# Self-attention weights multiplied by their reciprocal sums before the transposition

## The diff under test

GpSimd gets a new turn n1 for each of the 8 groups: it multiplies the 4 exponential tiles (128x512) by the reciprocals of their sums, ahead of the transposition, which now waits for it. The reciprocals are taken by group (8 turns r1 in place of 2). The turns rp1 and R1, and two 128x128 transpositions in each PV1, are gone; the turn O1, the multiplication on VectorE, becomes a copy out of PSUM on ScalarE. The exponentials have 3 buffers in place of 2. All orders of turns are new, in the opening and closing too, and the input x of the second batch is loaded earlier.

```diff
-        es1 = room(2, 512)
+        es1 = room(3, 512)
...
-            ("x", 0),
+            ("x", 0), ("x", 1),
...
-            ("x", 1),
...
-                if name[0:4] == "rp1_":
-
-                    if b or k:
-                        pool.wait_ge(dense_written, dense.at("PV1_0", b) if k else dense.at("PV1_1", b - 1))
+                if name[0:3] == "n1_":
                     pool.wait_ge(rs1_ready.sem, rs1_ready.at(b, k + 1))
-                    g.tensor_copy(rrep1[:, :, :].rearrange("p t (h d) -> p t h d", h=HPT),
-                                  rs1[:, :, HPT * k:HPT * (k + 1), :].broadcast_to([P, NT, HPT, D])).then_inc(rrep1_ready.sem, 1)
+                    e, h = es1[:, (SELF_GROUPS * b + k) % 3, :].rearrange("p (w h m) -> p w h m", w=NT, h=2), 2 * k
+                    g.tensor_tensor(e, e, rs1[:, :, h:h + 2, :].broadcast_to([P, NT, 2, P]), ALU.mult).then_inc(p1_ready.sem, 1)
...
                 if name[0:3] == "e1_":
                     if b:
-                        act.wait_ge(rs1_ready.sem, rs1_ready.at(b - 1, g // 4 + 1))
+                        act.wait_ge(rs1_ready.sem, rs1_ready.at(b - 1, g + 1))
                     act.wait_ge(max1_ready.sem, max1_ready.at(b, g + 1))
-                    if b or g >= 2:
-                        act.wait_ge(dense_written, dense.at(f"T1_{(g - 2) % SELF_GROUPS}", b if g >= 2 else b - 1))
+                    if b or g >= 3:
+                        act.wait_ge(dense_written, dense.at(f"T1_{(g - 3) % SELF_GROUPS}", b if g >= 3 else b - 1))
...
-                if name[0:3] == "R1_":
-                    if b or g:
-                        act.wait_ge(oT1_ready.sem, oT1_ready.at(b, g))
+                if name[0:3] == "O1_":
                     act.wait_ge(dense_written, dense.at(f"PV1_{g}", b))
-                    A(rT1[:, :], dense_bank(f"PV1_{g}", b)[:, T:2 * T], ACT.Copy).then_inc(rT1_ready.sem, 1)
+                    A(oT1[:, g, :], dense_bank(f"PV1_{g}", b)[:, 0:T], ACT.Copy).then_inc(oT1_ready.sem, 1)
...
                 if name[0:3] == "r1_":
                     if b:
-                        dve.wait_ge(rrep1_ready.sem, rrep1_ready.at(b - 1, g + 1))
-                    dve.wait_ge(exp1_ready.sem, exp1_ready.at(b, 16 * g + 16))
-                    v.reciprocal(rs1[:, :, HPT * g:HPT * (g + 1), 0], ssum1[:, :, HPT * g:HPT * (g + 1), 0]).then_inc(rs1_ready.sem, 1)
-                if name[0:3] == "O1_":
-                    bank = dense_bank(f"PV1_{g}", b)
-                    dve.wait_ge(rT1_ready.sem, rT1_ready.at(b, g + 1))
-                    v.tensor_tensor(oT1[:, g, :], bank[:, 0:T], rT1[:, :], ALU.mult).then_inc(oT1_ready.sem, 1)
+                        dve.wait_ge(p1_ready.sem, p1_ready.at(b - 1, g + 1))
+                    dve.wait_ge(exp1_ready.sem, exp1_ready.at(b, 4 * g + 4))
+                    v.reciprocal(rs1[:, :, 2 * g:2 * g + 2, 0], ssum1[:, :, 2 * g:2 * g + 2, 0]).then_inc(rs1_ready.sem, 1)
...
                     if name[1] == "1":
-                        pe.wait_ge(exp1_ready.sem, exp1_ready.at(b, 4 * g + 4))
-                        src = es1[:, g % 2, :]
+                        pe.wait_ge(p1_ready.sem, p1_ready.at(b, g + 1))
+                        src = es1[:, (SELF_GROUPS * b + g) % 3, :]
...
-                                mm(bank[32 * j:32 * j + 32, w * P:(w + 1) * P], va1[:, w, 4 * g + j, u * D:u * D + 2 * D],
-                                   et1[:, j, (2 * w + u) * P:(2 * w + u + 1) * P], u, 2)
-                    pe.wait_ge(rrep1_ready.sem, rrep1_ready.at(b, g + 1))
-                    for w in range(NT):
-                        last = nc.tensor.transpose(bank[:, T + w * P:T + (w + 1) * P], rrep1[:, w, :], ident[:, :])
+                                last = mm(bank[32 * j:32 * j + 32, w * P:(w + 1) * P], va1[:, w, 4 * g + j, u * D:u * D + 2 * D],
+                                          et1[:, j, (2 * w + u) * P:(2 * w + u + 1) * P], u, 2)
```

More of the change, by code:

```diff
@@ L32 @@
 PE_ORDER = [
[L33 to L48, removed]
+    "",
+    "PV2_2@-1 M5@-2 q2@0 H0@2 hT1@1 S2_0@0",
+    "S2_1@0 M6@-2 q1@1 T2_13@-1 T2_14@-1 k1@1 H1@2",
+    "M7@-2 T2_15@-1 S1_0@1 T2_0@0 v1@1",
+    "PV2_3@-1 H2@2 T2_1@0 lg@2 S1_1@1 S2_2@0 co@-1",
+    "T2_2@0 T1_0@1 ym0@-2 H3@2",
+    "v2@0 T1_1@1 S2_3@0 S1_2@1",
+    "T2_3@0 ym1@-2 ctxT@3",
+    "T1_2@1 Y0@2 T2_4@0 PV2_0@0",
@@ L49 @@
+    "H6@2 T1_3@1 S1_3@1 S2_4@0",
+    "PV1_0@1 T2_5@0 T1_4@1 T2_6@0 H4@2 Y1@2 T1_5@1 hT3@-1",
+    "T2_7@0 S2_5@0",
+    "T1_6@1 T1_7@1 H5@2 kp@3 nxT@3 PV1_1@1 g@2",
+    "M0@-1 sc@3 T2_8@0 PV2_1@0 so@1 S2_6@0 S2_7@0 T2_9@0 M1@-1",
+    "Y2@2 T2_10@0 PT@3 k2@1 T2_11@0 M2@-1 evT@3 hT2@1 M3@-1",
+    "lgT@3 T2_12@0 M4@-1",
 ]
 ACT_ORDER = [
[L51 to L65, removed]
@@ L66 @@
-    "evT@3 M3@-1",
+    "M3@-2 lgT@2 M4@-2 R2_2@-1 t2_12@-1 e2_14@-1 M5@-2 q2@0 e2_15@-1",
+    "hT1@1 H0@2 M6@-2 q1@1",
+    "x16_3@-1 t2_13@-1 e2_0@0 e2_1@0 t2_14@-1 k1@1",
+    "H1@2 M7@-2 t2_15@-1 e2_2@0 e1_0@1",
+    "e1_1@1 R2_3@-1",
+    "e2_3@0 t2_0@0 t2_1@0 H2@2 e1_2@1 t2_2@0 t1_0@1 e2_4@0 e1_3@1 x16_0@0",
+    "e2_5@0 H3@2 t1_1@1 t2_3@0 lg@2 e1_4@1",
+    "",
+    "t1_2@1 ctxT@3 e2_6@0 e1_5@1 e2_7@0 R2_0@0",
+    "t2_4@0 t1_3@1 H6@2 O1_0@1 e1_6@1 t2_5@0 x16_1@0 t1_4@1 e1_7@1",
+    "t2_6@0 H4@2 e2_8@0",
@@ L67 @@
+    "t1_5@1 hT3@-1 e2_9@0 t1_6@1 t2_7@0 t1_7@1 H5@2 kp@3 nxT@3",
+    "O1_1@1 e2_10@0 g@2 M0@-1 e2_11@0 t2_8@0",
+    "R2_1@0 sc@3 M1@-1 t2_9@0 t2_10@0 PT@3",
+    "x16_2@0 e2_12@0 k2@1 M2@-1 t2_11@0 evT@3 e2_13@0",
+    "hT2@1",
 ]
 DVE_ORDER = [
[L69 to L84, removed]
+    "top0@0 M6@-2",
+    "top1@0 r2b_3@-1",
+    "top2@0 m1_0@1 M7@-2",
+    "m1_1@1 top3@0 r1_0@1 O2_3@-1 r1_1@1 v1@1 r2a_0@0 lg@2",
+    "m1_2@1 top4@0 m1_3@1 co@-1",
+    "r1_2@1 top5@0 st3@-1 r2b_0@0 ym0@-2 v2@0 r1_3@1",
@@ L85 @@
+    "m1_4@1 top6@0 pr@2 m1_5@1 mix@2 r1_4@1 ym1@-2 Y0@2",
+    "top7@0 O2_0@0 r2a_1@0 m1_6@1 m1_7@1 r1_5@1",
+    "top8@0 r2b_1@0 st0@3 r1_6@1",
+    "r1_7@1 top9@0 Y1@2",
+    "top10@0 zg@2",
+    "top11@0 M0@-1 nm@3 r2a_2@0 so@1 O2_1@0",
+    "st2@1 p0@3 top12@0 M1@-1",
+    "Y2@2 x1@2 top13@0 M2@-1 r2b_2@0 st1@2 M3@-1",
+    "top14@0 M4@-1 O2_2@0",
+    "top15@0 M5@-1 r2a_3@0",
 ]
 POOL_ORDER = [
[L87 to L101, removed]
-    "",
+    "",
+    "mk2@0 H1@2 n1_0@1",
+    "mk3@0 n1_1@1 mk4@0 n1_2@1 mk5@0",
+    "rp2_0@0 nrm3@-1 n1_3@1 H2@2",
+    "mk6@0 n1_4@1 H3@2",
+    "n1_5@1",
+    "mk7@0",
+    "n1_6@1 n1_7@1 nrm0@3 H6@2 mk8@0 mk9@0",
+    "rp2_1@0 gw1@1",
+    "H4@2 H5@2 mk10@0",
+    "mk11@0 nrm2@1 mk12@0 rp2_2@0 mk13@0",
@@ L103 @@
+    "nrm1@2 mk14@0",
+    "mk15@0 H0@3 gw2@0 mk0@1",
+    "mk1@1",
+    "",
+    "rp2_3@0",
 ]
@@ L118 @@
     "",
+    "bias2@3 x@5",
+    "gate3@1",
+    "store@0",
+    "",
+    "",
+    "",
+    "gate2@2",
     "bias1@4",
+    "",
     "",
@@ L563, in build @@
         m8 = room(NT, H, TOPK)
-        rrep1 = room(NT, P)
         rrep2 = room(P)
-        rT1 = room(T)
         rT2 = room(P)
@@ L641, in build @@
         et1_ready = signal("self_weightsT_ready", SELF_GROUPS)
-        rs1_ready = signal("self_recip_ready", NC)
-        rrep1_ready = signal("self_recip_spread_ready", NC)
-        rT1_ready = signal("self_recipT_ready", NC)
+        rs1_ready = signal("self_recip_ready", SELF_GROUPS)
+        p1_ready = signal("self_weights_normalised", SELF_GROUPS)
         rT2_ready = signal("cross_recipT_ready", 4)
@@ L1163, in _ @@
                         w, h = n // 2, HPT * c + 2 * r + n % 2
-                        A(es1[:, g % 2, n * P:(n + 1) * P], score_bank("S1", g, b)[:, n * P:(n + 1) * P], ACT.Exp,
+                        A(es1[:, (SELF_GROUPS * b + g) % 3, n * P:(n + 1) * P], score_bank("S1", g, b)[:, n * P:(n + 1) * P], ACT.Exp,
                           bias=nms[:, g % 2, n:n + 1], accum_out=ssum1[:, w, h, :]).then_inc(exp1_ready.sem, 1)
```

## What the kernel has to compute

```python
scores = jnp.einsum('bnqhd,bnkhd->bnhqk', q, k) / sqrt(D)   # 2 windows of 128 tokens, 16 heads of 16 channels
attn = jax.nn.softmax(scores, axis=-1)                      # exp(s - max) / sum
o = jnp.einsum('bnhqk,bnkhd->bnqhd', attn, v).reshape(B, L, C)
return roll(o) @ w_so + b_so
```

## Baseline

| | before |
|---|---|
| median of 3 runs | 1805.02 us (1804.81 to 1806.63) |
| profiled execution, time | 1802.46 us |
| its span | 1799.8 us |
| TensorE (PE) busy | 1756.5 us, 98% |
| VectorE (DVE) busy | 1381.2 us, 77% |
| GpSimd (POOL) busy | 1334.4 us, 74% |
| ScalarE (ACT) busy | 1110.0 us, 62% |
| granted TensorE clock, mean | 0.998 |

### One profiled run, no edit

How to read it: one execution, slowest core, us unless ns; L and a number is a source line. 1 busy time by engine, 2 the same in 40 slices (tenths; PEclk the granted TensorE clock), 3 DMA queues, 4 the chain that set the end, 5 groups by cost and what they waited for, 6 DMA issues and landing times. The chain is left out here.

```text
span 1799.8 us, 37444 instructions
## 1 busy us (share of the span) xinstructions
PE 1756.5 (98%) x12163; PEld 1455.0 (81%) x12163; DVE 1381.2 (77%) x4920; ACT 1110.0 (62%) x3292; POOL 1334.4 (74%) x1117
## 2 busy tenths in 40 slices
PE   7999999999999999999999999999999999999887
PEld 5878888888888888888888888888888888877666
DVE  2243888887878788787888878788787778899993
ACT  1355767666666666666666767666566766667542
POOL 0445898877787777778778777878678778787881
PEclk9999999999999999999999999999999999999999
DMA  9012000000000000000000000000000000000000
GB/s 328 11 35 74 2 16 7 16 13 22 4 22 13 24 13 7 27 7 22 13 25 13 7 28 7 22 13 25 10 8 21 16 22 7 7 19 19 7 13 15
DMA packets 39754, 44.18 MB, mean 25 GB/s; under 512 B 4915, under 2 KB 35417, under 8 KB 39305
## 3 DMA queue, kind: packets, MB, share of 16 engines
q1 hardware_dynamic: 35030, 37.54, 7.0%
q10 hardware_dynamic: 4531, 4.25, 0.8%
HBM read 37.48 MB, written 4.29 MB: 23 GB/s over the span
## 5 line engine op out<-in xcount | busy, mean ns | idle before, releaser
L949 POOL TENSOR_SCALAR work<-work 128x512 f32<-128x512 f32 x256 | 391.8, 1531 | 106.3 <-DVE work L1458 89.4
L953 POOL TENSOR_TENSOR work<-work 128x512 f32<-128x512 f32 x256 | 327.4, 1279 | 108.8 <-ACT work L1191 90.9
L1508 PE MATMUL bank<-work,w 128*128 128x256 f32 x1792 | 406.0, 380 | 0.4 <-ACT work L1043 0.4
L1508 PEld LDWEIGHTS bank<-work,w 128*128 128x128 f32 x1792 | 335.7, 191 | 44.8 <-issue 2.2
L1508 PE MATMUL bank<-work 128*32 128x128 f32 (+4 forms) x4308 | 288.6, 342 | 4.0 <-ACT work L1142 0.9
L1191 ACT ACTIVATE work<-bank,nmc 128x256 f32<-128x256 f32 x512 | 217.5, 488 | 85.8 <-DVE work L1451 74.3
L1508 PE MATMUL bank<-work,wm 128*128 128x256 f32 x1072 | 247.2, 381 | 3.2 <-ACT work L1131 2.6
L1443 DVE MAX8 work<-bank 128x8 f32<-128x256 f32 x512 | 192.8, 418 | 70.7 <-PE bank L1508 70.7
L1508 PEld LDWEIGHTS bank<-work 128*32 128x32 f32 (+2 forms) x4308 | 173.3, 131 | 76.7 <-issue 57.9
L1680 PE MATMUL bank<-ident,work 128*128 128x128 f32 x1536 | 219.6, 275 | 12.3 <-DVE work L1492 5.4
L1508 PEld LDWEIGHTS bank<-work,wm 128*128 128x128 f32 x1072 | 199.8, 191 | 30.8 <-issue 3.7
(11 more groups left out here) (168 smaller groups left out, 2848.1 us busy)
## 6 DMA issues: line engine op xcount, KB each, us to landing
bias_row<-gate_rows SPq DMA_DIRECT2D x48, 128.0 KB, 2.9
gate_row<-gate_rows SPq DMA_DIRECT2D x48, 128.0 KB, 3.0
ctx_in<-in_ctx_dram ACTq DMA_DIRECT2D x15, 256.0 KB, 2.7
work<-in_L_xcond_e_w_dram SPq DMA_DIRECT2D x6, 512.0 KB, 6.3
w<-in_L_xcond_e_w_dram SPq DMA_DIRECT2D x6, 512.0 KB, 9.2
wm<-in_L_xcond_w_m_dram SPq DMA_DIRECT2D x6, 512.0 KB, 5.8
work<-in_L_xcond_w_ada_dram SPq DMA_DIRECT2D x1, 2304.0 KB, 10.4
res<-in_x_dram SPq DMA_DIRECT2D x16, 128.0 KB, 2.1
```

Of the source, the lines that this page charges most:

```text
L949: g.tensor_scalar(s2[:, k % 2, :], s2[:, k % 2, :], 0.5 * REPLACED, None, ALU.is_le).then_inc(mask_ready.sem, 1)
L953: g.tensor_tensor(e, e, s2[:, k % 2, :], ALU.mult).then_inc(p2_ready.sem, 1)
L1508: return nc.tensor.matmul(out_, lhsT, rhs, start=(k == 0), stop=(k == n - 1))
```

## On the chip

Change in run time: +0.81%.

The kernel became slower: 1818.64 us (median of 4 runs, 1816.27 to 1819.68) against 1805.60 us before (4 runs, 1804.81 to 1806.63), a ratio of 1.0081 with a 95% interval of 1.0069 to 1.0092. The profiled execution took 1818.93 us, its span is 1817.2 us. It lies outside the predicted range.

The account below looks back on a forecast made before the run. The prediction took TensorE to bound the kernel. It summed 1805 us, less 9 to 14 for removed transpositions, plus 1 to 4 for new TensorE waits, to about 1794 us, with a range from 1782 to 1812.

Parts of the forecast that it names:

- What bounds the kernel: TensorE, busy 599.3 of 600 us from 300 to 900 us; only changing its work or starving it moves the end.
- The removed work: On TensorE, 64 transpositions gone, four for each batch: 14 us at 0.22 us each, 9 us as lower bound.
- my lower bound: For the 64 transpositions removed from TensorE: one weight load of 0.14 us each, 9 us in all.
- GpSimd's added work: 128 multiplications at 1.28 us, less 32 copies: 151 us; GpSimd at about 88%, 1 to 4 us of new TensorE waits.
- The new orders: All engines' turn orders: the forecast sum gave them no term of their own.
- The rival that the prediction gave for a slower end: GpSimd at 88% delays masks and weights; TensorE waits 24 us against 12 saved: 1817 us. Slower by over 0.2%: chance 0.20.

## Looking back

### Why the prediction was wrong

**What bounds the kernel: right.** I said that TensorE does, and that only its work and its waits move the end. With the 64 transpositions alone left out, and nothing else changed, the kernel fell from 1806.1 to 1798.3 us.

**The removed work: mis-sized.** I put it at 9 to 14 us, by 0.22 us of busy time or one weight load of 0.14 us each. It measured 7.8 us by the medians, 0.12 us each; the interval, 4 to 10 us, leaves room for my lower bound and none for 14. In TensorE's pipeline the next 128x128 transposition starts 0.109 us after the one before, and a whole PV1, the turn in which two of them stood, went from 1.378 to 1.105 us between starts, 0.137 us for each transposition. Both terms of mine were lengths of instructions, where the distance of their starts counts. (The terms as they stood, 1805 less 9 to 14 plus 1 to 4, are 1792 to 1800, with 1796 in the middle and not the 1794 that I gave. It changes nothing here.)

**GpSimd's added work: its duration right to a fifth, its effect too small.** I took 1.28 us from the mask multiplication; n1 took 1.04 us. GpSimd went to 86% of the stretch from 300 to 900 us, as forecast (about 88%). But I gave it 1 to 4 us of waits in TensorE. With n1 cut to one column of 128 the kernel took 1810.8 us, against 1818.6: the work alone costs 7.9 us. The traces show one place where it does so. Once in a batch a transposition of the cross-attention waits for a bank that VectorE has yet to read, by the starts of instructions 0.97 us with the whole n1 and 0.10 us with the short one. That is 0.87 of the 1.27 us by which the whole n1 lengthens a repeated batch. Why VectorE is late there is argued and not shown. From 300 to 1500 us it waited for GpSimd's masks 38.0 us with the whole n1, 20.6 us with the short one, 16.0 us in the new orders with no n1 at all and 4.8 us before the change. But its own work got longer as well: it was busy 1382.1 us with the whole n1 and 1368.7 us with the short one. Whether GpSimd's late masks or VectorE's own longer instructions make it late was not separated. That it is one blocked place in GpSimd's queue, a mask behind an n1 that waits, was tested and fell: with the two exchanged the kernel took 1819.7 us.

**The new orders: the step that failed.** The sum has no term for them; I took them as free. They are the larger part of the loss. With n1 left out, and with it the hand-over from the exponentials through VectorE and GpSimd to the transposition, the new orders took 1810.0 us, where the old ones without the transpositions took 1798.3: 11.8 us. What else differs between these two is in this number as well, and no run separates it: 6 more reciprocals in each batch, the heads' copy on ScalarE in place of the multiplication on VectorE, no spreading on GpSimd, the third buffer and the earlier load of x. Most of it takes work away or gives room, which makes the orders the likely whole of it; that is an argument.

So the main cause of the slower kernel is the new orders, at 11.8 us, and behind them n1's work, at 7.9 us, against the 7.8 us that the removed transpositions gave. In steps from run to run: 1806.1 us before, 7.8 less without the transpositions, 11.8 more with the new orders, 0.8 more with the hand-over, 7.9 more with n1's work, and that is the kernel after. The steps are differences of one chain of medians, so that they add up proves nothing. The 0.8 us lie within the spread of the runs without n1 (1807.4 to 1811.2), so in the new orders the hand-over has no cost that can be told from nothing. The 11.8 and the 7.9 us are far outside it.

What the new orders give for this shows in the old ones. There, with the reciprocals and n1 put where the exponentials of their group had been done, the same hand-over costs 63.1 us (1798.3 to 1861.4, n1 short) and n1's work 28.7 us (to 1890.0), a lower granted clock included. A reading of this, not shown: the detour through two more engines needs the transposition further from the exponential, and what stood there had to go elsewhere. Whether that has to cost 11.8 us is open. No other set of orders was tried, and these may simply be less good than the old ones for the rest of the kernel.

Where the orders lose it could be read in part. The score turns (S1 and S2, 32 rows of the array for each matmul) cost as much for two neighbours as for one. The timeline of the kernel before, an S2 and an S1 side by side, 12 matmuls:

```profile
894.08 1.15 PE L1508 MATMUL bank<-work 32*128 32x512 f32 x12
```

and of the kernel after, an S1 alone and an S2 alone:

```profile
908.03 1.13 PE L1501 MATMUL bank<-work 32*128 32x256 f32 x8
...
957.72 1.13 PE L1501 MATMUL bank<-work 32*128 32x512 f32 x4
```

With the step into them, from start to start, the pair takes 1.169 us, the S1 alone 1.156 and the S2 alone 1.152: a neighbour is worth 1.14 us. The Trainium skill, page "TensorE: Matmul & The Clock Gate", Part 3 (packing small matmuls), says that matmuls on different row groups run at the same time; the rows above agree. Counted over the whole run, the old orders put 74 pairs of score turns side by side and the new ones 70, which is 4.6 us. All runs of score and PV turns together took 264.5 us in the old orders without the transpositions and 269.7 us in the new ones without n1, 5.2 us of the 10.6 by which the two spans differ.

The lost pairs do not explain the repeated order, though. Between H0 (the first turn of the expert layer) of batch 7 and H0 of batch 11, four periods of the repeated order, both have 20 pairs, five in each batch, and the period is still 1.26 us longer, 106.54 for 105.28 us. The runs of score and PV turns give 0.34 us of that. In two of the four batches TensorE waits 0.7 us in front of k1, the keys of the self-attention, 0.35 us on average. And in the new order TensorE changes 27 times in a batch between turns on the full array, on 32 rows and on 32 columns, in the old one 22 times; going from the full array into such a turn takes 0.093 us more than staying. The rest stands in steps of 0.05 to 0.1 us in front of other turns, too short to leave a hole in the busy time. These counts overlap, and none was tried in a run of its own: which places of the orders cost the 11.8 us stays open.

**The rival that the prediction gave for a slower end: near in time, half right in cause.** It gave 1817 us, from GpSimd being late and TensorE waiting 1.5 us in a batch. n1's work does cost 1.27 us in a repeated batch, but this alone would have ended near 1798.3 + 7.9 = 1806.2 us, no change. That its time came near 1818.6 is luck: the 11.8 us of the new orders are not in it.

### What to carry to other kernels

When a diff moves work to another engine and also brings new orders for all engines, give the orders a term of their own in the sum: in this kernel, whose bounding engine is 98% busy, they came with a loss of 11.8 us where the removed work was worth 7.8. Size what is removed by the distance of the starts of neighbouring instructions, not by their length or busy time, and look for the bounding engine's waits in the number of instructions for each stretch as well. And count pairs and changes in the repeated order, not over the whole run alone: here the whole run showed 4 lost pairs and the repeated order none. Before a detour through two more engines is added to a chain, count what stands between its ends now: with no room there it cost 92 us here, in orders made for it nothing that could be measured beyond its work, but those orders were 11.8 us worse.

### What the hardware showed that was not expected

- Score matmuls, on 32 rows each, of two neighbouring turns run together when nothing stands between them: 12 of an S2 and an S1 in 1.15 us, 4 or 8 alone in 1.13 us. Going into a run of such turns from full-array ones costs 0.093 us (0.202 us to the next start in place of 0.109) and leaving it some 0.09 (0.518 us behind a 512-column matmul, whose own step on the full array is 0.432 or a little less). The Trainium skill, page "TensorEngine Tiling (Array Packing)", Key Properties, says that a change of tiling mode drains TensorE; the trace agrees, with these numbers.
- n1, whose second operand is 4 numbers in each partition spread over 512 columns, took 1.04 us on GpSimd, the same multiplication with two full operands 1.29 us.
- A multiplication on VectorE by one number for each partition (L1363, 128x256, from 300 to 1500 us) took 0.918 us on average in the kernel after and 0.478 us with n1 shortened, with nothing else changed (first row after, second with the short n1):

```profile
L1363 DVE TENSOR_SCALAR work<-work,r 128x256 f32<-128x256 f32 x22 | 19.3, 918 | 0.4
L1363 DVE TENSOR_SCALAR work<-work,r 128x256 f32<-128x256 f32 x22 | 9.6, 478 | 0.4
```

  The Trainium skill, page "SBUF — State Buffer", Who interferes with whom, has VectorE and GpSimd share one pair of ports that one of them holds for a whole instruction; the two numbers fit that, and no run here isolates it.
